# Attention scores with keys on partitions: transposes replaced by a softmax across partitions, and two-bank jobs by one-bank jobs

### What does this kernel compute?

```python
xg = x.reshape(b, G, c // G, n)                       # b 16, c 512, n 1024, G 8
mean = xg.mean(axis=(2, 3), keepdims=True)
var = xg.var(axis=(2, 3), keepdims=True)
xn = ((xg - mean) * jax.lax.rsqrt(var + EPS)).reshape(b, c, n)
xn = xn * gamma[:, None] + beta[:, None]
q = jnp.einsum('oc,bcn->bon', wq, xn) + bq[:, None]
k = jnp.einsum('oc,bcn->bon', wk, xn) + bk[:, None]
v = jnp.einsum('oc,bcn->bon', wv, xn) + bv[:, None]
attn = jax.nn.softmax(jnp.einsum('bci,bcj->bij', q, k) / c ** 0.5, axis=-1)
out = jnp.einsum('bcj,bij->bci', v, attn)
out = jnp.einsum('oc,bcn->bon', wp, out) + bp[:, None]
return x + out.reshape(b, c, h, w)
```

### What was edited?

The operands of the score matmuls trade places, so that a score tile has 128 keys on the partitions and a half of the queries (512) on the free axis, which is the layout that V reads, and the transposes are gone. Maximum and sum now run over the partitions and the eight key tiles: VectorE combines the tiles one after the other, transposes the result in 32x32 blocks, reduces, gathers the four quadrants, reduces again and spreads the row over all partitions (a fold). The maximum is subtracted in a pass of its own, ScalarE takes the exponential and then the high part, and the sum is divided out on the output of V. The key bias is a column: VectorE weighs and adds the image's channels and folds that too, ahead of the first Y drain in the first image, and ScalarE adds it as it drains the scores. Jobs are of one bank and one half, in a ring of six banks; the two other banks hold the row maximum and the running maximum. In each job two matmuls in a row have the same weights, then one has the low part's. The weights of M arrive as pairs in one matrix, those of N likewise, with half as many loads and splits; the first four Y jobs are taken chunk by chunk.

```diff
-            def rows_job(job, slot, l_hi, l_lo, r_hi, r_lo, before=None, between=None, halves=(range(NH),)):
-                claim(job)
-                K = len(l_hi)
-                for streams in halves:
-                    for k in range(K):
-                        if before is not None:
-                            before(k)
-                        todo = passes(l_hi[k], l_lo[k], streams)
-                        for n, (l, h, part) in enumerate(todo):
-                            r = (r_hi, r_lo)[part][k]
-                            last = pe.matmul(acc[slot][:, h * H:(h + 1) * H], l, r[:, h * H:(h + 1) * H],
-                                             start=(k == 0 and n < len(streams)),
-                                             stop=(k == K - 1 and n >= 2 * len(streams)))
-                        if k == K - 1:
-                            last.then_inc(acc_filled, 1)
-                        if between is not None:
-                            between(k)
...
-                def transposes(i, h):
-                    n = SIDE_T + 2 * i + h
-                    if b == 0 and i == 0 and h == 0:
-                        pe.wait_ge(ident_ready, 1)
-                    if h == 0:
-                        pe.wait_ge(prob_ready, NT * b + i + 1)
-                    pe.wait_ge(side_drained, sjob + (1 if i == 0 else n - 1))
-                    for t in range(JT):
-                        j = h * JT + t
-                        last = pe.transpose(side[:, h, t * P:(t + 1) * P], prob[i % PB][:, j * P:(j + 1) * P], ident)
-                    last.then_inc(side_filled, 1)
-                def r_sum():
-                    pe.wait_ge(r_lo_ready, b + 1)
-                    pe.wait_ge(side_drained, sjob)
-                    for h in range(NH):
-                        last = pe.matmul(side[:, h, :], ones_r[:, :], at_hi[:, 0, h * H:(h + 1) * H],
-                                         start=True, stop=True)
-                    last.then_inc(side_filled, 1)
...
+            def passes(l_hi, l_lo, r_hi, r_lo):
+                return ((l_hi, r_hi), (l_hi, r_lo), (l_lo, r_hi))
...
+                def y_step(job, h, c, k):
+                    steps = passes(m_hi[:, k, tile(c)], m_lo[:, k, tile(c)], xn_hi[:, k, half(h)], xn_lo[:, k, half(h)])
+                    for n, (l, r) in enumerate(steps):
+                        last = pe.matmul(acc(job)[:, :], l, r, start=(k == 0 and n == 0), stop=(k == CT - 1 and n == 2))
+                    if k == CT - 1:
+                        last.then_inc(y_filled, 1)
+                if b == 0:
+                    for k in range(CT):
+                        pe.wait_ge(m_drained, k + 1)
+                        pe.wait_ge(xn_lo_ready, k + 1)
+                        for c in range(CT):
+                            if k == 0:
+                                claim(first + c)
+                            y_step(first + c, 0, c, k)
+                for n in range(CT if b == 0 else 0, YJ):
+                    claim(first + n)
+                    for k in range(CT):
+                        if n == 0:
+                            pe.wait_ge(xn_lo_ready, CT * b + k + 1)
+                        y_step(first + n, n // CT, n % CT, k)
+                for n in range(SJ):
+                    h, t = n // NT, n % NT
+                    claim(first + S0 + n)
+                    if h == 0 and t == 0:
+                        pe.wait_ge(y_drained, YJ * b + CT)
+                    if h == 0 and t == NT // 2:
+                        pe.wait_ge(y_drained, YJ * b + YJ)
+                    for k in range(CT):
+                        steps = passes(y_hi[:, k, tile(t)], y_lo[:, k, tile(t)], xn_hi[:, k, half(h)], xn_lo[:, k, half(h)])
+                        for m, (l, r) in enumerate(steps):
+                            last = pe.matmul(acc(first + S0 + n)[:, :], l, r, start=(k == 0 and m == 0),
+                                             stop=(k == CT - 1 and m == 2))
+                    last.then_inc(s_filled, 1)
+                for t in range(ZJ):
+                    claim(first + Z0 + t)
+                    if t == 0 and b == 0:
+                        pe.wait_ge(n_drained, CT)
+                    for k in range(CT):
+                        steps = passes(xn_hi[:, k, tile(t)], xn_lo[:, k, tile(t)], n_hi[:, k, :], n_lo[:, k, :])
+                        for m, (l, r) in enumerate(steps):
+                            last = pe.matmul(acc(first + Z0 + t)[:, :], l, r, start=(k == 0 and m == 0),
+                                             stop=(k == CT - 1 and m == 2))
+                    last.then_inc(z_filled, 1)
+                for n in range(VJ):
+                    h, c = n // CT, n % CT
+                    claim(first + V0 + n)
+                    for k in range(NT):
+                        if n == 0:
+                            pe.wait_ge(z_drained, ZJ * b + k + 1)
+                        if c == 0:
+                            pe.wait_ge(at_lo_ready, SJ * b + NT * h + k + 1)
+                        steps = passes(z_hi[:, k, tile(c)], z_lo[:, k, tile(c)], at_hi[:, k, half(h)], at_lo[:, k, half(h)])
+                        for m, (l, r) in enumerate(steps):
+                            last = pe.matmul(acc(first + V0 + n)[:, :], l, r, start=(k == 0 and m == 0),
+                                             stop=(k == NT - 1 and m == 2))
+                    last.then_inc(v_filled, 1)
+                    if more and n < 2:
...
+                def scores_in(n):
+                    act.wait_ge(s_filled, SJ * b + n + 1)
+                    if n >= NT:
+                        act.wait_ge(at_lo_ready, SJ * b + n - NT + 1)
+                    elif b > 0:
+                        act.wait_ge(at_lo_ready, SJ * b + n - NT + 1)
+                    act.activation(score[:, n % NT, :], acc(first + S0 + n)[:, :], ACT.Identity,
+                                   bias=r_col[:, n % NT:n % NT + 1]).then_inc(s_drained, 1)
+                def exps(h, t):
+                    act.wait_ge(shifted, SJ * b + NT * h + t + 1)
+                    act.activation(score[:, t, :], score[:, t, :], ACT.Exp, scale=SCALE).then_inc(exp_ready, 1)
+                    act.wait_ge(exp_ready, SJ * b + NT * h + t + 1)
+                    act.activation(at_hi[:, t, half(h)], score[:, t, :], ACT.Copy).then_inc(at_hi_ready, 1)
...
+            def over_partitions_of_quads(src, op, at, moved=None):
+                done = dve.transpose(turned, src)
+                if moved is not None:
+                    done.then_inc(moved, 1)
+                else:
+                    step_of_fold(done)
+                return lambda: step_of_fold(dve.tensor_reduce(
+                    quad[:, 0, at:at + BL], turned.rearrange("p (b s) -> p b s", s=Q), op=op, axis=AX.X))
+            def over_quads(op, width):
+                dve.wait_ge(fold_step, steps)
+                for q in range(1, QUADS):
+                    step_of_fold(dve.tensor_copy(quad[0:Q, q, 0:width], quad[q * Q:(q + 1) * Q, 0, 0:width]))
+                dve.wait_ge(fold_step, steps)
+                step_of_fold(dve.tensor_reduce(total[0:Q, 0:width], quad[0:Q, :, 0:width].rearrange("p q s -> p s q"),
+                                               op=op, axis=AX.X))
+                dve.wait_ge(fold_step, steps)
+            def to_row(dst):
+                for q in range(1, QUADS):
+                    step_of_fold(dve.tensor_copy(total[q * Q:(q + 1) * Q, 0:BL], total[0:Q, 0:BL]))
+                dve.wait_ge(fold_step, steps)
+                step_of_fold(dve.transpose(dst.rearrange("p (b s) -> p b s", s=Q),
+                                           total[:, 0:BL].unsqueeze(2).to_broadcast([P, BL, Q])))
+            def key_bias(nb):
+                for h in range(NH):
+                    for c in range(CT):
+                        if h > 0 and c == 0:
+                            dve.wait_ge(fold_step, steps)
+                        if c == 0:
+                            dve.tensor_scalar(r_part[:, :], x_in[:, c, half(h)], w_col[:, c:c + 1], None,
+                                              ALU.mult).then_inc(r_added, 1)
+                        else:
+                            dve.wait_ge(r_added, NH * CT * nb + CT * h + c)
+                            dve.scalar_tensor_tensor(r_part[:, :], x_in[:, c, half(h)], w_col[:, c:c + 1], r_part[:, :],
+                                                     ALU.mult, ALU.add).then_inc(r_added, 1)
+                    dve.wait_ge(r_added, NH * CT * nb + CT * h + CT)
+                    reduce_quads = over_partitions_of_quads(r_part[:, :], ALU.add, h * BL)
+                    dve.wait_ge(fold_step, steps)
+                    reduce_quads()
+                over_quads(ALU.add, NH * BL)
+                for q in range(QUADS):
+                    done = dve.tensor_scalar(r_col[q * Q:(q + 1) * Q, :],
```

(205 more changed lines are left out.)

670 lines of the change are left out of this document (269 added, 401 removed).

### What did one profiled run look like?

How to read it: one execution, slowest core, us unless ns; L and a number is a source line. 1 busy time by engine, 2 the same in 40 slices (tenths; PEclk the granted TensorE clock), 3 DMA queues, 4 the chain that set the end, 5 groups by cost and what they waited for, 6 DMA issues and landing times.

```text
span 319.2 us, 3315 instructions; the slowest of 8 cores (314.2 to 319.2 us)
## 1 busy us (share of the span) xinstructions
PE 309.1 (97%) x1395; PEld 252.7 (79%) x1395; DVE 154.3 (48%) x250; ACT 85.4 (27%) x115; POOL 2.9 (1%) x10
## 2 busy tenths in 40 slices
PE   7977999999999999999999999999999999999995
PEld 5755888888888888888888888888888888888884
DVE  3686999855545543641691163345555442111021
ACT  3354913314333431200310141223433341100000
POOL 0001000000000000000100000000000000000000
PEclk9999899999999999999999999999999999999999
DMA  7987914074000000003022410000000000011311
GB/s 154 312 275 191 176 46 131 2 212 184 2 0 0 2 0 0 0 3 131 0 81 119 143 54 2 0 0 2 0 0 0 2 0 0 2 66 66 133 66 66
DMA packets 8222, 20.92 MB, mean 66 GB/s; under 512 B 912, under 2 KB 1168, under 8 KB 8208
## 3 DMA queue, kind: packets, MB, share of 16 engines
q1 hardware_dynamic: 8208, 20.72, 21.1%
HBM read 16.52 MB, written 4.19 MB: 65 GB/s over the span
## 4 chain that ended last, share of the span: by engine, by line
PE 90%; DMA 5%; SPq 2%; DVE 1%; ACT 0%; issue 0%; DVEq 0%
PE acc L310 69%; PE acc L324 14%; PE side L419 4%; DMA x_in<-x 3%; PE acc L335 2%; DMA r_part<-wv 2%; SPq L189 1%; DVE late L637 1%; PE setup_acc L335 1%; SPq L192 1%; ACT at_hi L528 0%; PE side L427 0%; DVEq L80 0%; DVE at_lo L594 0%; DVE mean_var L640 0%
## 5 line engine op out<-in xcount | busy, mean ns | idle before, releaser
L310 PE MATMUL acc<-yz_hi,xn_hi 128*128 128x512 f32 x128 | 41.6, 406 | 0.0
L310 PE MATMUL acc<-at_hi,yz_hi 128*128 128x512 f32 x128 | 40.9, 390 | 0.0
L310 PE MATMUL acc<-at_hi,yz_lo 128*128 128x512 f32 x128 | 40.7, 389 | 0.0
L310 PE MATMUL acc<-at_lo,yz_hi 128*128 128x512 f32 x128 | 40.7, 389 | 0.0
L310 PE MATMUL acc<-yz_lo,xn_hi 128*128 128x512 f32 x128 | 39.8, 392 | 0.0
L310 PE MATMUL acc<-yz_hi,xn_lo 128*128 128x512 f32 x128 | 39.6, 391 | 0.0
L560 ACT ACTIVATE at_hi<-side 128x512 fp32r<-128x512 f32 x32 | 19.2, 599 | 57.8 <-PE side L419 57.8
L784 DVE SCALAR_TENSOR_TENSOR x_res<-acc,g_col,x_res 128x1024 f32<-128x1024 f32 (+2 forms) x10 | 10.6, 1070 | 46.5 <-PE acc L310 46.5
L767 DVE CUSTOM_DVE_ANT_0 work<-acc,work 128x1024 f32<-128x1024 f32 x16 | 19.6, 1225 | 26.5 <-PE acc L310 26.5
L761 DVE TENSOR_TENSOR at_lo<-side,at_hi 128x512 fp32r<-128x512 f32 x32 | 22.1, 690 | 19.8 <-ACT at_hi L560 19.5
L310 PEld LDWEIGHTS acc<-yz_hi,xn_lo 128*128 128x128 f32 x128 | 24.0, 188 | 5.4
(11 more groups left out here) (97 smaller groups left out, 367.0 us busy)
## 6 DMA issues: line engine op xcount, KB each, us to landing
x_in<-x SPq DMA_DIRECT2D x8, 512.0 KB, 9.3
x_res<-x SPq DMA_DIRECT2D x8, 512.0 KB, 4.0
out<-x_res SPq DMA_DIRECT2D x7, 512.0 KB, 2.7
work<-wk SPq DMA_DIRECT2D x4, 256.0 KB, 6.9
work<-wq SPq DMA_DIRECT2D x4, 256.0 KB, 7.8
x_res<-wp_t SPq DMA_DIRECT2D x4, 256.0 KB, 11.5
work<-wq_t SPq DMA_DIRECT2D x1, 1024.0 KB, 7.9
work<-wk_t SPq DMA_DIRECT2D x1, 1024.0 KB, 10.6
```

What stands on the lines that cost most here:

```text
L310: last = pe.matmul(acc[slot][:, h * H:(h + 1) * H], l, r[:, h * H:(h + 1) * H], start=(k == 0 and n < len(streams)), stop=(k == K - 1 and ...
```

### How long did it take before?

| | |
|---|---|
| device time, median of 3 runs | 319.84 us (319.5 to 320.38) |
| span of the profiled execution, slowest core | 319.2 us (all cores 314.2 to 319.2) |
| TensorE busy | 309.1 us, 97% |
| TensorE weight loads | 252.7 us, 79% |
| VectorE busy | 154.3 us, 48% |
| ScalarE busy | 85.4 us, 27% |
| chain of waits by engine | TensorE 90%, DMA 5% |
| mean granted TensorE clock of that core | 0.995 |

### Faster or slower?

Faster: a run takes 1.7% less time than it did.

The kernel after took 314.41 us (313.99 to 314.85) against 319.92 us of the kernel before, a ratio of 0.983 (95% interval 0.981 to 0.984). The slowest core's span of the profiled execution went from 319.2 to 312.2 us. TensorE is busy for 293.9 us (94%) instead of 309.1, VectorE for 215.6 us (69%) instead of 154.3, ScalarE for 108.6 us (35%) instead of 85.4.

The account below looks back on a forecast made before the run. TensorE was taken to bound the kernel from the first projection on. The terms summed as 319.8 - 15 - 3 + 7 + 4 + 1 = 313.8 us; the likeliest time was put at 313 us, range 304 to 322.

Parts of the forecast that it names:

- Transposes and sums, 15 us: On TensorE's path: 32 groups of four transposes at 0.44 us and two key-bias column sums at 0.47 us go, 14 + 0.9 us.
- The pairing of weight loads buys nothing: In TensorE's matmul jobs: the new order of weight loads gains nothing; the 1152 matmuls stay at 262 us.
- The first projection 3 us earlier: At the start: fewer, larger staging loads and chunk-by-chunk projections let the first projection start some 3 us earlier.
- The wait of 7 us near 50 us: First image: key bias ahead of the first projection drain, six banks full, so a TensorE gap of about 7 us.
- The load of VectorE, some 90 us an image: On VectorE: added work of some 90 us an image against 131 us of TensorE, so mean load is no problem.
- the 44 operations: On VectorE: maxima, subtractions and sums over key tiles, about 44 added operations of 128x512 an image at 0.68 us.
- The value stage 2 us late in each image: Before each attention-value stage: last lows of Z come behind fold and subtractions, about 2 us an image.
- The fold estimate of 4 us: On VectorE: five folds across partitions an image, estimated at 4 us each.
- The danger named on the other side: Folds before attention-value: 6 us each instead of 4 gives 328 us; chance of slower by over 0.3%: 0.18.
- The end, 1 us: At the kernel's end: a second operation per output piece adds 1 us.

### Why was the prediction right, and where a step of it was wrong?

The prediction was 313 us, and 314.4 us was measured. Its sum was: minus 15 us for the transposes and the key-bias sums that leave TensorE, minus 3 us for an earlier first projection, plus 7 us for a wait in the first image, plus 4 us for late starts of the value stage, plus 1 us at the end. The first, third and last terms held in kind. The second and fourth were wrong and nearly cancelled, and that the number came so close is in part this luck.

The main cause. TensorE's stream bounded the kernel before without a gap, and the transposes were part of it: with them alone left out, so that the value stage gets no probabilities to work on, the kernel before took 307.18 us instead of 323.19 us, 15.5 us less by the ratio. In the traces of before and after, what lies between the images' 1152 matmuls of 0.2267 us went from 17.2 to 9.0 us. Some 16.3 us of transposes and sums went. New are a wait of 4.8 us and 1.9 us of slow clock behind it, both due to the key-bias column that VectorE now makes ahead of the first drain, and a wait of 1.4 us for a bank. With the column moved behind four drains the wait is gone, and the kernel has 0.965 of the time of before instead of 0.989 on that chip. So the change took about 16 us off TensorE and gave 5 to 8 us of it back through the column in the first image.

Point by point:

- Transposes and sums, 15 us: the price of a group was read as its 0.44 us in the chain. Two runs of 12 matmuls with a group between them start 3.20 us apart, against 2.72 us for the 12 alone, so a group costs 0.48 us. 32 groups and two sums of 0.47 us are 16.3 us, and the term was 1.3 us too small.
- The pairing of weight loads buys nothing: with the jobs of the kernel before put in that order and nothing else taken from the new kernel, the time rose by 1.5%, while 192 matmuls took 43.53 us as before. Per matmul the step held. That the order brings TensorE earlier to a chunk that isn't drained was not seen. In the kernel after such a wait doesn't show in any stage behind the first; that its six one-bank jobs are the reason was not tested.
- The first projection 3 us earlier: this failed. Y began at 37.58 us, against 37.64 us before. It was argued from the number of loads, which isn't what ends last there. On VectorE the last split of the value and output weights stands behind the statistics and two normalisations and ended at 34.6 us; the last 12 matmuls of the weight product waited 1.9 us for it and went first.
- The wait of 7 us near 50 us: TensorE waited 4.8 us, from 55.8 us on. With the 1.9 us of slow clock behind it, which the sum had no term for, it cost 6.7 us. The column took 11.1 us on VectorE; its weights were there in time. The wait of 1.4 us for the bank of the fourth job, near 40 us, had no term either.
- The load of VectorE, some 90 us an image: the terms named with it come to about 61 us (30 for the 44 operations, 11 for the outputs, 20 for the folds), and the rest is what was there before. VectorE was busy for 215.6 us, 25.7 of them in the first 40 us, so some 95 us an image. That the mean load is no problem held.
- The value stage 2 us late in each image: this failed, the lateness was 0. The fold estimate of 4 us was good (3.7 us for the maximum, 116.31 to 120.01 us). Mis-sized, as far as the rows show, were the plain operations: 0.68 us is the duration of one, but independent ones start 0.60 us apart, and the 29 of them between the end of the score stage (111.4 us) and the last low part of Z make 2.4 us of difference. That low part came 0.5 us before TensorE needed it. The Trainium skill, page "VectorE: DVE Perf Modes", section "The TRN2 errata", has 58 + N cycles at 0.96 GHz for an operation between two SBUF operands, which makes an estimate of 594 ns at N = 512 and which it calls too low for the duration of a single operation, and (N + 151) / 0.96, 691 ns, for the duration of an fp32 addition. The trace has 684 ns of duration and 600 ns from start to start, the latter for operations that read a bank too.
- The danger named on the other side, folds of 6 us and a time of 328 us, did not come about, but the way there is real: with the maximum's folds done twice, 3.7 us more for each of four, the kernel took 1.029 of the time of before instead of 0.983 to 0.989. VectorE was busy for 69% of the span, but for 98% of the 20 us around the start of the value stage.
- The end, 1 us: 1.2 us.

### What carries over to other kernels?

Work that is interleaved with a bound engine's stream costs its start-to-start time in full, and taking it away gains just that; then look at what the work that replaces it stands in front of. A long piece of side work is to be put behind the first drains and not ahead of them, since TensorE can run on only as far as its banks go: here one moved block was worth 5 to 8 us. For a helper engine, compare the time of its next deadline with the starts of its operations in that stretch; its share over the whole span (69%) says nothing about a margin of 0.5 us.

### What did the runs show of the hardware that was not expected?

- The price of a wait of TensorE goes on behind it: after 4.8 us idle the clock was at 1.2 GHz (starts 0.43 us apart) for 3.5 us, and after waits of 1.4 us in front of every third matmul it fell there too.
- On two of the three chips the granted clock fell to 0.81 for some 10 to 15 us at a time in streams without any wait, with starts 0.2625 us apart, and the kernel before took 322 to 323 us there instead of 320. The Trainium skill, page "TensorE: Matmul & The Clock Gate", section "Seeing it yourself", describes a limiter that takes a die to 13/16 (0.8125) of the clock when three or more of its cores run dense matmuls, and holds it while the load lasts. The level agrees. The holding agrees with one execution only, of 351.86 us, in which the four cores of a die had a mean clock of 0.82 to 0.83. It doesn't agree with the others: in the profiled execution of the kernel before, all eight cores were as busy and had a clock of 1.00 in every window between 40 and 310 us.
- VectorE can reduce 128x512 over the partitions and spread the result over all of them in 3.7 us, with two transposes in 32x32 blocks, two reductions and six copies of 32x16 at 0.17 us.
